# A two-level product on seven multiplications: T2's product in a PSUM bank of its own, T3's product carrying x A

## The edit

T2's product goes into a bank W of its own, as one matmul of 512 columns a step. T3 has its sign turned, and its product begins accumulator Z and carries 16 columns for x A of the second batch's first half, without the difference that GpSimd made. The kept first product becomes the sum U2 in place, the kept second product becomes U4 = U2 + it (before: product 0 + product 1, made ahead of U2), and C12 has a tile of its own.

```diff
-    X, Y, Z = 0, 1, 2
-    CHAIN = [X, Y, Z, X, Z, Y, Z]
-    FIRST = [True, True, True, False, False, False, False]
-    WIDES = [None, None, 1, 0, None, None, 2]
-    NARROWS = [None, 0, None, None, 1, 2, None]
+    X, Y, Z, W = 0, 1, 2, 3
+    CHAIN = [X, Y, W, X, Z, Y, Z]
+    FIRST = [True, True, True, False, True, False, False]
+    WIDES = [None, None, None, 0, 1, None, 2]
+    NARROWS = [None, 0, 1, None, None, 2, None]
...
-        BANKS = psum[0:3]
-        Y_BANK = psum[Y][:, 0, :]
+        BANKS = {X: psum[0], Z: psum[1]}
+        SINGLE = {Y: psum[2][:, 0, :], W: psum[2][:, 1, :]}
...
-            def difference_of_a(j):
-                pool.wait_ge(a_loaded, 32 * (j + 1))
-                nc.gpsimd.tensor_tensor(a_raw[:, 3], a_raw[:, 3], a_raw[:, 2], ALU.subtract).then_inc(a_diff, 1)
+            def low_late(j):
+                pool.wait_ge(late_hi, j + 1)
+                nc.gpsimd.tensor_tensor(late_slots(LO), a_raw[:, 2:4], plain(late_slots(HI)), ALU.subtract).then_inc(late_lo, 1)
...
             def make_u2(j):
                 dve.wait_ge(done, N * j + 3)
                 dve.wait_ge(s1_ready, j + 1)
-                plus(quarters(u2[:, :]), of_chain(Z), quarters(s1[:, :])).then_inc(u2_ready, 1)
+                plus(u2[:, :], SINGLE[W], u2[:, :]).then_inc(u2_ready, 1)
+
+            def make_u4(j):
+                dve.wait_ge(s5_ready, j + 1)
+                dve.wait_ge(u2_ready, j + 1)
+                plus(u4[:, :], u4[:, :], u2[:, :]).then_inc(u4_ready, 1)
...
-            def make_s15(j):
-                dve.wait_ge(s1_ready, j + 1)
-                dve.wait_ge(s5_ready, j + 1)
-                plus(s5[:, :], s5[:, :], s1[:, :]).then_inc(s15_ready, 1)
...
-                make_s15(j)
                 make_u2(j)
+                make_u4(j)
...
-                    if CHAIN[i] == Y:
-                        parts = [(Y_BANK, w_narrow[:, NARROWS[i], k, b, :])]
-                    elif NARROWS[i] is not None:
-                        parts = [(banks[:, h, 0:Q], w_narrow[:, NARROWS[i], k, b, Q * h:Q * (h + 1)]) for h in range(2)]
+                    if single:
+                        parts = [(SINGLE[CHAIN[i]], w_narrow[:, NARROWS[i], k, b, :])]
...
                 if i == 2 and not first:
-                    pe.wait_ge(yo_ready, j)
-                    pe.wait_ge(c21_ready, j)
+                    pe.wait_ge(u2_ready, j)
...
                 if i == 4:
-                    pe.wait_ge(u2_ready, j + 1)
+                    pe.wait_ge(late_lo, j + 1)
+                    if not first:
+                        pe.wait_ge(yo_ready, j)
+                        pe.wait_ge(c21_ready, j)
```

More of the change, by code:

```diff
@@ L81, in conditional_residual @@
         n_now = sb("n_now", [C, 2, 2, D], F32R)
-        s1 = sb("s1", [C, HALF], FP32)
-        s5 = sb("s5", [C, HALF], FP32)
         u2 = sb("u2", [C, HALF], FP32)
+        u4 = sb("u4", [C, HALF], FP32)
+        c12 = sb("c12", [C, HALF], FP32)
         y_part = sb("y_part", [C, 2, RANK], FP32)
@@ L90, in conditional_residual @@
         index = sb("index", [1, 2, BATCH], I32)
-        ones = sb("ones", [P, 3, RANK], F32R)
+        ones = sb("ones", [P, 2, RANK], F32R)
         ca = sb("ca", [P, 1], FP32)
@@ L148, in conditional_residual @@
         x_lo = sem("x_lo")
-        a_diff = sem("a_diff")
         a_hi = sem("a_hi")
         a_lo = sem("a_lo")
-        a4_hi = sem("a4_hi")
-        a4_lo = sem("a4_lo")
+        late_hi = sem("late_hi")
+        late_lo = sem("late_lo")
         n_diag = sem("n_diag")
@@ L159, in conditional_residual @@
         s5_ready = sem("s5_ready")
-        s15_ready = sem("s15_ready")
+        u4_ready = sem("u4_ready")
         u2_ready = sem("u2_ready")
@@ L193, in conditional_residual @@
         STATIONARY = [A11, S1, S2, A12, A21, S4, A22]
-        a_sums = u2[:, 3 * D:4 * D]
+        a_sums = c12[:, 3 * D:4 * D]
         B11, B12 = raw_w[:, 0:KC, 0:HALF], raw_w[:, 0:KC, HALF:O]
@@ L217, in conditional_residual, with second_slot, late_slots @@
         FIRST_RAW = a_raw[:, 0:4:2].rearrange("p b k r -> p k b r")
[L219 to L225, removed]
+        def second_slot(part):
+            return w_wide[:, 0, :, part, Q:Q + RANK]
+        def late_slots(part):
+            return w_wide[:, 1:3, :, part, Q:Q + RANK]
         def of_chain(c):
@@ L282, in _ @@
                     load_x(1, O_)
-            sp.dma_start(u2[0:SUBJECTS, 0:D], bias.rearrange("d s -> s d"), allow_slow_non_contiguous=True).then_inc(bias_loaded, 16)
+            sp.dma_start(c12[0:SUBJECTS, 0:D], bias.rearrange("d s -> s d"), allow_slow_non_contiguous=True).then_inc(bias_loaded, 16)
             sp.wait_ge(index_loaded, 32)
@@ L293, in _ @@
             for r, at_col in enumerate((D, D, 2 * D)):
-                sp.dma_start(scratch_bias[:, r, :], u2[0:SUBJECTS, at_col:at_col + D]).then_inc(bias_kept, 16)
+                sp.dma_start(scratch_bias[:, r, :], c12[0:SUBJECTS, at_col:at_col + D]).then_inc(bias_kept, 16)
             sp.wait_ge(a_reduced, 1)
@@ L300, in _ @@
             next_x(1, O_)
-            sp.wait_ge(a4_lo, 1)
+            sp.wait_ge(late_lo, 1)
             load_a(1)
@@ L318, in body @@
                     next_x(j + 1, O_)
-                    sp.wait_ge(a4_lo, j + 1)
+                    sp.wait_ge(late_lo, j + 1)
                     load_a(j + 1)
@@ L351, in _ @@
                                     pattern=[[RANK, ADAPTERS]], channel_multiplier=-1).then_inc(masked, 1)
-            def low_a4(j):
-                pool.wait_ge(a4_hi, j + 1)
-                nc.gpsimd.tensor_tensor(a4_slot(LO), a_raw[:, 3], plain(a4_slot(HI)), ALU.subtract).then_inc(a4_lo, 1)
             def low_a(j):
@@ L359, in low_a @@
                 nc.gpsimd.tensor_tensor(first_slots(LO), FIRST_RAW, plain(first_slots(HI)), ALU.subtract)
-                nc.gpsimd.tensor_tensor(b_slots(LO), a_raw[:, 1:3], plain(b_slots(HI)), ALU.subtract).then_inc(a_lo, 1)
-            def difference_of_a(j):
-                pool.wait_ge(a_loaded, 32 * (j + 1))
-                nc.gpsimd.tensor_tensor(a_raw[:, 3], a_raw[:, 3], a_raw[:, 2], ALU.subtract).then_inc(a_diff, 1)
+                nc.gpsimd.tensor_tensor(second_slot(LO), a_raw[:, 1], plain(second_slot(HI)), ALU.subtract).then_inc(a_lo, 1)
+            def low_late(j):
+                pool.wait_ge(late_hi, j + 1)
+                nc.gpsimd.tensor_tensor(late_slots(LO), a_raw[:, 2:4], plain(late_slots(HI)), ALU.subtract).then_inc(late_lo, 1)
             def add_identity(j):
@@ L382, in _ @@
                 diagonal(0, k)
-            difference_of_a(0)
             low_a(0)
+            low_late(0)
             pool.wait_ge(w_loaded[2], 16)
@@ L391, in _ @@
             for h in range(2):
-                nc.gpsimd.tensor_tensor(B12[:, 2 * h:2 * h + 2], B22[:, 2 * h:2 * h + 2], B12[:, 2 * h:2 * h + 2], ALU.subtract).then_inc(t_ready[2], 1)
+                nc.gpsimd.tensor_tensor(B12[:, 2 * h:2 * h + 2], B12[:, 2 * h:2 * h + 2], B22[:, 2 * h:2 * h + 2], ALU.subtract).then_inc(t_ready[2], 1)
             pool.wait_ge(t_ready[1], 2)
@@ L397, in _ @@
                 nc.gpsimd.tensor_tensor(B21[:, 2 * h:2 * h + 2], B21[:, 2 * h:2 * h + 2], B11[:, 2 * h:2 * h + 2], ALU.subtract).then_inc(t_ready[3], 1)
-            low_a4(0)
             add_identity(0)
@@ L405, in _ @@
             nc.gpsimd.memset(plain(b_now[:, :, :]), 0.0).then_inc(b_cleared, 1)
-            difference_of_a(1)
             low_a(1)
             def body(j, more=True):
-                low_a4(j)
+                low_late(j)
                 add_identity(j)
@@ L414, in body @@
                 if more:
-                    difference_of_a(j + 1)
                     low_a(j + 1)
@@ L462, in high_a, with high_late @@
                 copy(first_slots(HI), FIRST_RAW)
[L463 to L467, removed]
+                copy(second_slot(HI), a_raw[:, 1]).then_inc(a_hi, 1)
+            def high_late(j):
+                act.wait_ge(a_loaded, 32 * (j + 1))
+                if type(j) is not int or j > 0:
+                    act.wait_ge(done, N * j)
+                copy(late_slots(HI), a_raw[:, 2:4]).then_inc(late_hi, 1)
             def high_n(j, p):
@@ L489, in keep_s1 @@
                 copy(y_part[:, 0, :], BANKS[X][:, 0, Q + RANK:Q + 2 * RANK])
-                copy(quarters(s1[:, :]), of_chain(X)).then_inc(s1_ready, 1)
+                copy(quarters(u2[:, :]), of_chain(X)).then_inc(s1_ready, 1)
             def keep_s5(j):
                 act.wait_ge(done, N * j + 2)
-                copy(s5[:, :], Y_BANK).then_inc(s5_ready, 1)
+                copy(u4[:, :], SINGLE[Y]).then_inc(s5_ready, 1)
             def high_c11(j):
@@ L501, in high_c22 @@
                 act.wait_ge(c22_ready, j + 1)
-                copy(g[:, C22, HI, :], s5[:, :]).then_inc(g_hi, 1)
+                copy(g[:, C22, HI, :], u4[:, :]).then_inc(g_hi, 1)
             def high_c12(j):
                 act.wait_ge(c12_ready, j + 1)
```

(65 more changed lines are left out.)

## What the kernel has to compute

```python
# x: (128 batches, 128 channels, 1024)
w = weights[subjects]                       # one 128x128 matrix per batch
x = x + einsum('bct,bcd->bdt', x, w) + bias[subjects][:, :, None]
H = einsum('btd,od->bto', x, W)             # W: 1024x1024
xa = einsum('btd,brd->btr', x, A[idx])      # rank 16
delta = einsum('btr,bor->bto', xa, Bm[idx]) * s[idx]
return x + H + delta
```

## Where the time went without the edit

| | |
|---|---|
| median of 3 runs | 1604.65 us (1603.57 to 1604.97) |
| profiled execution, its own time | 1604.11 us |
| its span in the trace | 1602.3 us, granted clock 0.993 |
| TensorE matmul busy | 1560.8 us (97%), 10422 instructions |
| VectorE, ScalarE, GpSimd busy | 1006.5 us (63%), 745.4 us (47%), 320.6 us (20%) |
| the chain that ended last | TensorE 95%, VectorE 2%, DMA 1% |

### One profiled run, no edit

The page is one execution under the profiler, slowest core; times in us unless marked ns, Lnnn a source line. Parts: engine busy times, 40 slices in busy tenths (PEclk is TensorE's granted clock), DMA queues, the critical chain, the costliest instruction groups (busy, mean ns, idle before and its releaser), DMA issues.

```text
span 1602.3 us, 36662 instructions
## 1 busy us (share of the span) xinstructions
PE 1560.8 (97%) x10422; PEld 1444.0 (90%) x10422; DVE 1006.5 (63%) x1765; ACT 745.4 (47%) x1755; POOL 320.6 (20%) x535
## 2 busy tenths in 40 slices
PE   4699999999999999999999999999999999999998
PEld 4499999999999999999999999999999999999997
DVE  7656656656656666666666666666666666666663
ACT  4344444444444444444444444444444444444443
POOL 4221121121121221221221221221221221221220
PEclk9899999999999999999999999999999999999999
DMA  4243333333333333333333333333333333333332
GB/s 164 72 140 115 122 125 115 123 123 117 124 122 118 124 120 119 124 119 119 125 119 119 126 119 119 126 119 119 126 119 119 125 120 119 124 120 119 124 121 83
DMA packets 95734, 192.91 MB, mean 120 GB/s; under 512 B 18618, under 2 KB 51796, under 8 KB 95724
## 3 DMA queue, kind: packets, MB, share of 16 engines
q1 hardware_dynamic: 95724, 192.80, 36.1%
HBM read 124.46 MB, written 68.27 MB: 120 GB/s over the span
## 4 chain that ended last, share of the span: by engine, by line
PE 95%; DVE 2%; DMA 1%; issue 1%; ACT 0%; SPq 0%; POOL 0%; DVEq 0%; POOLq 0%
PE bank L814 80%; PE bank L852 11%; PE bank L854 4%; PE bank L846 1%; DVE w_narrow L610 1%; DVE raw_w L610 0%; DMA raw_w<-wt_dram 0%; DVE xs L610 0%; DVE w_wide L610 0%; DMA scratch_v<-b_now 0%; DVE s L613 0%; DVE s_raw L610 0%; DVE w_first L610 0%; PE bank L906 0%; DVE raw_ab L739 0%
## 5 line engine op out<-in xcount | busy, mean ns | idle before, releaser
L814 PEld LDWEIGHTS bank<-w_wide,xs 128*128 128x128 f32 x4608 | 599.1, 189 | 33.8 <-DVE xs L610 8.7
L814 PE MATMUL bank<-w_wide,xs 128*128 128x272 f32 (+1 forms) x4608 | 610.0, 285 | 12.1 <-DVE s L613 8.2
L814 PE MATMUL bank<-w_narrow,xs 128*128 128x512 f32 (+1 forms) x3072 | 569.9, 338 | 1.3 <-DVE w_narrow L610 1.3
L814 PEld LDWEIGHTS bank<-w_narrow,xs 128*128 128x128 f32 x3072 | 469.7, 190 | 62.5 <-issue 1.6
L814 PE MATMUL bank<-w_first,xs 128*128 128x288 f32 (+1 forms) x1536 | 213.4, 291 | 16.6 <-POOL w_wide L360 16.6
L852 PE MATMUL bank<-g,n_now 128*128 128x512 f32 x768 | 220.5, 395 | 0.6 <-DVE zt L613 0.6
L814 PEld LDWEIGHTS bank<-w_first,xs 128*128 128x128 f32 x1536 | 202.6, 191 | 16.6 <-issue 16.6
L610 DVE TENSOR_TENSOR xs<-x_raw,xs 128x512 fp32r<-128x512 f32 x256 | 193.3, 755 | 12.7 <-ACT xs L425 4.0
L355 POOL TENSOR_TENSOR w_wide<-a_raw,w_wide 128x64 fp32r<-128x64 f32 x64 | 48.4, 756 | 583.5 <-ACT w_wide L425 583.5
L610 DVE TENSOR_TENSOR xs<-s_raw,xs 128x512 fp32r<-128x512 f32 x192 | 140.1, 730 | 39.3 <-ACT xs L425 39.2
L613 DVE TENSOR_TENSOR s_raw<-x_raw 128x512 f32<-128x512 f32 x64 | 44.4, 694 | 190.7 <-DMA x_raw<-xt_dram 190.7
(11 more groups left out here) (73 smaller groups left out, 1060.2 us busy)
## 6 DMA issues: line engine op xcount, KB each, us to landing
x_raw<-xt_dram SPq DMA_DIRECT2D x128, 512.0 KB, 3.3
out_dram<-o_sb SPq DMA_DIRECT2D x128, 512.0 KB, 2.7
b_now<-scratch_b SPq DMA_DIRECT2D x512, 64.0 KB
a_raw<-at_dram SPq DMA_DIRECT2D x128, 64.0 KB, 2.2
n_raw<-w_dram SPq DMA_DIRECT2D x128, 64.0 KB, 1.9
raw_w<-wt_dram SPq DMA_DIRECT2D x4, 1024.0 KB, 7.0
b_now<-scratch_v SPq DMA_DIRECT2D x128, 12.0 KB
zt<-scratch_bias SPq DMA_DIRECT2D x128, 1.5 KB
```

What stands on the lines that cost most here:

```text
L814: last = nc.tensor.matmul(to, xs[:, i, a, k, :], moving, start=(FIRST[i] and k == 0 and n == 0), stop=(k == KC - 1 and n == 2), skip_group ...
```

## Timing with the edit

New time over old: 0.9967, so close to no change.

The kernel takes 1599.09 us (1598.29 to 1601.14, 7 runs) where the kernel before took 1604.58 us (1603.46 to 1604.97, 7 runs beside them). The ratio is 0.9967, 95% interval 0.9958 to 0.9977: faster by 0.33%. The time lies in the range given, 0.3 us above its lower end; the gain is 5.5 us where 3.4 us were forecast.

A forecast was written before the change was run, and what follows sets the result against it. TensorE was taken to bound the kernel: T2 from 2.91 to 2.78 us and T3 from 2.83 to 2.91 save 0.05 us a pair, 3.2 to 3.5 us for 64, giving 1601.2 us, between 1598.8 and 1603.6.

The forecast's parts named there:

- the range given: The whole kernel's time was forecast between 1598.8 and 1603.6 us, around 1601.2 us.
- That nothing else would matter in a steady round: After the start, only what TensorE issues can move the time in middle rounds, unless a new wait appears.
- The way to slower: VectorE's moved sum delays C22; product 6 waits some 0.6 us in 62 rounds, giving about 1638 us; chance of slower 0.04.
- The size: On TensorE, 12 matmuls fewer with the same columns save 0.05 us a pair, 3.2 to 3.5 us for 64.
- The step that failed: In the run of 36 narrow matmuls, 5.61 us less twelve 512s (2.78) leaves 2.83 us for the T3 product.
- its widening: The T3 product on TensorE, made wide, goes from 2.83 to 2.91 us.
- its gain: The T2 product on TensorE, made narrow in one bank, goes from 2.91 to 2.78 us.
- the 2 us that were left for the rounding of starts: Allowance on the whole forecast: starts in the profile rounded to 0.01 us leave about 2 us open.

## Looking back

### Why the prediction was right, and which step missed

A round is the work on one pair of batches: products 0 to 6, each 4 steps of 3 passes, so 12 matmuls of 512 columns or 24 of about half of that. T2's product is product 2, T3's is product 4.

**The main cause.** The kernel is 5.5 us faster (1599.09 us against 1604.58) mainly because T2's product is issued as one matmul of 512 columns a pass instead of two, so 12 matmuls go from a round while TensorE, busy for all of the 1400 us between 100 and 1500 us, streams as many columns as before. With that product split into 256 + 256 again, in the same bank and with all else as changed, the kernel took 1603.08 us instead of 1599.09: 4.0 of the 5.5 us came back. A round grew from 23.993 to 24.053 us, against 24.067 us before the change.

**That nothing else would matter in a steady round: right.** GpSimd's subtraction, left out of the kernel before, made no difference: 1604.08 us beside 1604.71, and a round of 24.067 us in both. The U4 sum, which moved behind the U2 sum on VectorE, delayed nothing: the C22 sum starts 0.20 us after product 4 ends and is done 1.83 us ahead of product 6. The way to slower, a wait of 0.6 us ahead of product 6, did not come.

**The size: short by a third.** The forecast was 3.2 to 3.5 us for 64 pairs, 0.05 us each; measured are 0.073 us a round. The step that failed took the rate of 512s in product 1, 0.2317 us each, for those of product 5, in order to part a run of 36 matmuls that holds T3's product and product 5. Product 1's run stands between outputs; product 5's is unbroken and took 2.75 us, not 2.78. So T3's product took 2.87 us before, not 2.83, and its widening cost 0.05 us, not 0.08. T2's product went from 2.90 to 2.79 us where 2.91 to 2.78 was forecast, so its gain was put 0.02 us too high. Products 1 and 5, with their matmuls unchanged, went from 2.78 to 2.79 and from 2.75 to 2.73 us, which was not foreseen. The sum (means over 57 rounds) is -0.11 + 0.05 + 0.01 - 0.02 = -0.07 us. These errors of 0.01 to 0.03 us partly cancel, which is luck; the rest was covered by the 2 us that were left for the rounding of starts.

Widening T3's product was two things at once. Without its 16 extra columns, and otherwise as changed, that product took 2.80 us and the kernel 1592.69 us: the columns cost 0.11 us a round, and moving the product to the tile of the wide operands, where it also begins its accumulator, took off 0.06 us.

**What a matmul costs is no constant.** Twelve matmuls more cost 0.06 us in product 2 when it alone was split, and 0.07 in product 2, 0.08 in product 1 and 0.14 in product 5 when these were all split (1619.29 us). That is 5 to 6, 7 and 12 ns each. Each matmul here has a weight load of its own (8749 matmuls and 8748 loads in 1400 us of the changed kernel), so this is the cost of the two together; no run parts them. The split form takes 2.85 to 2.87 us in each of these products; it is the 512s that take 2.73 us unbroken and 2.79 us with outputs between. Moving two outputs from the second product of 512s to the next, a product of 272 + 256 columns, brought it to 2.73 us and the kernel to 1594.01 us. So the change found the smaller gain of 0.11 us in T2's product because the outputs break it.

The Trainium skill, TensorE: Matmul & The Clock Gate, section Back-to-back issue gap, says that in a stream of weight loads and matmuls the spacing is set by both. These traces fit that but do not prove it: over 1400 us of the steady part the weight loads were busy 1268.96 us in the changed kernel and 1359.08 us with all three products split, which is the slower one. The same section gives an isolated matmul of N columns N/2.4 + 2.5 ns at the full clock, which was granted here (1.00 in those 1400 us); by that, an estimate from the page, 12 matmuls more cost 0.03 us, where these runs show 0.06 to 0.14 us.

**What stays open.** Of the 5.5 us about 1.5 did not come back with T2's product split again. In the rounds that is 0.0135 us, 0.8 us in all: with T2's product split again that product took 2.85 us where the kernel before, with 16 columns more, took 2.90; this, T3's 0.05, product 5's 0.02 and product 1's 0.01 nearly cancel. Why product 5 is 0.02 us shorter was not settled; all of it lies in the first two of its four steps, and the last two took 0.68 us each before and after. Of the span, 0.28 us fell before the steady rounds, which was not followed up, and 0.38 us behind them. The latter is not TensorE's: from the end of ScalarE's last copy to the end of the span, when the last store to memory goes out, the kernel before took 3.48 us, the changed one 3.11 and the kernel before without the subtraction 3.08, in one profiled execution each. Whether the change has a part in that is not shown.

### What to carry to other kernels

Where TensorE's rows show no idle time, count its instructions as well as its columns: the same columns in fewer matmuls saved 0.06 to 0.14 us for 12 of them. Take a rate from the very run it is used for: a rate read beside interleaved work was 1% off for an unbroken run (2.78 us against 2.75), and this 0.03 us is large beside a forecast gain of 0.05 us. Here interleaved work went better into a product that is split anyway: moving two outputs there gave 5.1 us, nearly as much again as the change.

### What the runs showed of the hardware that was not expected

A run of twelve 128x512 matmuls took 2.73 to 2.75 us unbroken and 2.79 us with two breaks by other matmuls, beyond the time of those. A run of 24 of 128x256 took 2.86 to 2.87 us in either case. The same 24 from another tile of SBUF took 2.80 us, and with 16 columns more on every second one 2.92 us. The first of these two differences came neither with one bank or two (2.87 us in both) nor with an accumulator begun or continued (2.87 us in both), so it goes with the tile; what of the tile, its rows of 272 elements instead of 512 or its place, these runs do not show.
